# DLRM interaction tower on one core: 512-sample steps, ten tables picked by one-hot matmul, seven of them through a ring from DRAM

## What was changed

A step has 512 samples (four tiles), so there are four; the layers still run on units of 256. Ten tables are picked rather than eight, at 512 columns, and the gathers fall from 19 to 17 for each tile. The halves of three tables stay in SBUF; those of the other seven are saved to DRAM in the first step and read back, 1 MB each, in each later step, through a ring of two slots. The one-hot buffer holds one table, handed over chunk by chunk, and the gathered rows have a ring of ten slots of four features. The features of four samples lie tight (108 columns, before 4 x 32 with padding), each bank of products is evicted by one copy of 108 x 864, and the scratch holds all 27 x 27 products, written and read for each tile on its own. Loops are unrolled. The diff, cut to its core:

```diff
-STEP = 256
+STEP = 512
 STEPS = BATCH // STEP
 TILES = STEP // 128
-NP = 8
-PICK_ROWS, PICK_PART = 1000, 125
-PICK_CHUNKS = PICK_ROWS // PICK_PART
+ALL_TILES = STEPS * TILES
+NP = 10
+PICK_ROWS = 1000
+PICK_CHUNKS = -(-PICK_ROWS // 128)
+LAST_ROWS = PICK_ROWS - (PICK_CHUNKS - 1) * 128
 PICKED = [f for f in range(FEATURES) if ROWS[f] == PICK_ROWS][:NP]
...
+RESIDENT = [2, 5, 8]
+STREAMED = [n for n in range(NP) if n not in RESIDENT]
+RING = 2
+STAGES = 6
+PIDS_RING = 4
...
+UNIT_TILES = 2
+UNIT = UNIT_TILES * 128
+UNITS = BATCH // UNIT
...
+ROW_SLOTS = 10
...
+def step_order(s):
+    t = TILES * s
+    picks = [("pick", s, n) for n in range(NP)]
+    out = []
+    early = turns(t)
+    if s > 0:
+        a, b = 2 * s - 2, 2 * s - 1
+        out += prods_of(t - 1)
+        out += woven(layers(a), early[:3], 2)
+        out += picks[:1] + early[3:] + [("y", a, 0)]
+        picks = picks[1:]
+        out += picks[:2] + woven(picks[2:], turns(t + 1), 1)
+    else:
+        out += picks[:2] + woven(picks[2:], early + turns(t + 1)[:2], 1) + turns(t + 1)[2:]
+    out += woven(prods_of(t), turns(t + 2)[:3], 2) + woven(prods_of(t + 1), turns(t + 2)[3:], 1)
+    if s > 0:
+        out += woven(layers(b), turns(t + 3)[:2], 2) + prods_of(t + 2)[:1] + [("y", b, 0)] + prods_of(t + 2)[1:]
+        out += turns(t + 3)[2:] if s < STEPS - 1 else []
+    else:
+        out += prods_of(t + 2) + turns(t + 3)
+    if s == STEPS - 1:
+        a = 2 * s
+        out += layers(a)[:2] + turns(t + 3)[2:3] + layers(a)[2:4] + turns(t + 3)[3:4] + layers(a)[4:] + turns(t + 3)[4:]
+        out += prods_of(t + 3)[:1] + [("y", a, 0)] + prods_of(t + 3)[1:]
+        out += [("last", c, 0) for c in range(KC1)]
+        out += layers(a + 1)[NC1:] + [("y", a + 1, 0)]
+    return out
...
-        gids_all = sb("gids_all", [128, STEPS, TILES * NG], i32)
-        gids = [sb(f"gids{p}", [128, TILES * NG], i32) for p in range(2)]
-        rows = sb("rows", [128, 2, TILES, NG * DIM], fp32)
-        features = sb("features", [128, TILES, GROUPS, QUADS, SLOT_PAD], fp32)
-        pids = sb("pids", [128, NP, STEP], i32)
-        onehot = sb("onehot", [128, 2, PICK_CHUNKS, STEP], f32r)
-        halves = sb("halves", [128, NP, HALVES, PICK_CHUNKS * DIM], f32r)
-        products = sb("products", [128, FEATURES, COLS], fp32)
-        x1 = sb("x1", [128, KC1, STEP], fp32)
-        x1_half = [sb(f"x1_half{h}", [128, KC1, STEP], f32r) for h in range(HALVES)]
+        gids = sb("gids", [128, STEPS, TILES * NG], i32)
+        rows = sb("rows", [128, ROW_SLOTS, TURN_WIDTH * DIM], fp32)
+        features = sb("features", [128, TILES, GROUPS, FEATURES, QUADS], fp32)
+        pids = sb("pids", [128, PIDS_RING, STEP], i32)
+        onehot = sb("onehot", [128, PICK_CHUNKS, STEP], f32r)
+        halves = sb("halves", [128, len(RESIDENT) + RING, PICK_CHUNKS, HALVES, DIM], f32r)
+        products = [sb(f"products{n}", [128, QUADS, FEATURES, GROUPS], fp32) for n in range(2)]
...
+        def slot_of(s, n):
+            if n in RESIDENT:
+                return RESIDENT.index(n)
+            return len(RESIDENT) + passing(s, n) % RING
...
+        def write_scratch(queue, tile):
+            for g in range(QUADS):
+                dst = scratch[tile % TILES, g, 0:FEATURES * FEATURES, :].rearrange("(i j) m -> i j m", i=FEATURES)
+                queue.dma_start(dst, products[tile % 2][g:PROD_ROWS:QUADS, g, :, :]).then_inc(scratch_written, 16)
+        def read_scratch(queue, tile, c, loaded):
+            by_quad = scratch[tile % TILES, :, :, :].rearrange("g f m -> g (f m)")
+            one_on = (FEATURES + 1) * GROUPS
+            for part, first, n in PAIR_READS[c]:
+                src = by_quad[:, first * GROUPS:first * GROUPS + n * one_on]
+                src = src.rearrange("g (i x) -> i g x", i=n)[:, :, 0:GROUPS]
+                dst = x1[part:part + n, 1 + c, :].rearrange("d (g t m) -> d g t m", g=QUADS, t=UNIT_TILES)
+                queue.dma_start(dst[:, :, tile % UNIT_TILES, :], src).then_inc(loaded, 16)
...
+            for tile in range(ALL_TILES):
+                s, t = divmod(tile, TILES)
+                for g, f in enumerate(GATHERED):
+                    i, j = divmod(g, TURN_WIDTH)
+                    q = tile * TURNS + i
+                    if j == 0 and q >= ROW_SLOTS:
+                        pool.wait_ge(turned_full, q - ROW_SLOTS + 1)
+                    pool.indirect_dma_start(
+                        rows[:, q % ROW_SLOTS, j * DIM:(j + 1) * DIM], None, tables[f][:, :],
+                        bass.IndirectOffsetOnAxis(ap=gids[:, s, t * NG + g:t * NG + g + 1], axis=0),
+                    ).then_inc(gathered[q % ROW_SLOTS], 16)
...
+            for n in range(NP):
+                sp.wait_ge(low_ready, n + 1)
+                if n + STAGES < NP:
+                    load_table(n + STAGES)
+                if n in STREAMED:
+                    z = passing(0, n)
+                    sp.dma_start(saved[z, :, :, :, :], halves[:, slot_of(0, n), :, :, :].bitcast(fp32)
+                                 ).then_inc(halves_saved[z % RING], 16)
...
+            def load_pids(g):
+                s, n = divmod(g, NP)
+                act.dma_start(pids[:, g % PIDS_RING, :], pick_ids[s, n, :].partition_broadcast(128)
+                              ).then_inc(pids_loaded[g % PIDS_RING], 16)
...
+                act.wait_ge(table_loaded[n % STAGES], 32 * (n // STAGES + 1))
                 if n == 0:
+                    act.wait_ge(padded, 1)
+                if n in STREAMED and passing(0, n) >= RING:
+                    z = passing(0, n) - RING
+                    act.wait_ge(halves_saved[z % RING], 16 * (z // RING + 1))
+                    act.wait_ge(shared_full, PLACE["pick", 0, STREAMED[z]] + 1)
+                slot = slot_of(0, n)
+                nc.scalar.copy(halves[:, slot, 0:PICK_CHUNKS - 1, 0, :], staged[n % STAGES][:, 0:PICK_CHUNKS - 1, :])
+                nc.scalar.copy(halves[0:LAST_ROWS, slot, PICK_CHUNKS - 1, 0, :],
+                               staged[n % STAGES][0:LAST_ROWS, PICK_CHUNKS - 1, :]).then_inc(high_ready, 1)
+            def load_halves(z):
+                if z - RING < len(STREAMED):
+                    act.wait_ge(halves_saved[z % RING], 16 * ((z - RING) // RING + 1))
+                j = z - len(STREAMED)
+                if j < len(STREAMED):
+                    act.wait_ge(halves_saved[j % RING], 16 * (j // RING + 1))
+                act.dma_start(halves[:, len(RESIDENT) + z % RING, :, :, :].bitcast(fp32), saved[z % len(STREAMED), :, :, :, :]
+                              ).then_inc(halves_loaded[z % RING], 16)
...
+                    dst = features[:, :, :, NG + n, :].rearrange("d t m g -> d (t m) g")
+                    nc.scalar.copy(dst, bank[:, :].rearrange("d (g x) -> d x g", g=QUADS)).then_inc(shared_free, 1)
+                    if s * NP + n + PIDS_RING < STEPS * NP:
+                        load_pids(s * NP + n + PIDS_RING)
+                    if n in STREAMED and len(STREAMED) <= passing(s, n) + RING < STEPS * len(STREAMED):
+                        load_halves(passing(s, n) + RING)
...
-            def copy_products(s, q, kind):
-                t, u = divmod(q, USES)
-                if q == 0 and first(s):
-                    act.wait_ge(padded, 1)
-                elif q == 0:
-                    act.wait_ge(scratch_written, s * 32)
-                act.wait_ge(prods_full, s * (TILES * USES) + q + 1)
-                if kind == CLOSING:
-                    dst, m0 = tile_block(products, FEATURES, [t]), GROUPS_PER_USE * u
-                else:
-                    dst, m0 = products, t * GROUPS + GROUPS_PER_USE * u
-                for g in range(QUADS):
-                    quad = slice(SLOT_PAD * g, min(SLOT_PAD * (g + 1), PROD_ROWS))
-                    last = nc.scalar.copy(dst[quad, :, m0:m0 + GROUPS_PER_USE],
-                                          prods[q % 2][quad, :, FEATURES * g:FEATURES * (g + 1)]
-                                          .rearrange("p m j -> p j m"))
-                last.then_inc(prods_free, 1)
-                if kind == CLOSING and q == TILES * USES - 1:
-                    act.wait_ge(prods_free, STEPS * (TILES * USES))
-                    act.wait_ge(pairs_loaded, s * (16 * PAIR_LOADS))
-                    write_scratch(act, [t], last_scratch_written)
+            def copy_products(tile, u):
+                q = tile * USES + u
+                if u == 0 and tile == 0:
+                    act.wait_ge(low_ready, NP)
+                elif u == 0 and tile >= 2:
+                    act.wait_ge(scratch_written, (tile - 1) * (16 * QUADS))
+                act.wait_ge(prods_full, q + 1)
+                m0 = GROUPS_PER_USE * u
+                nc.scalar.copy(products[tile % 2][0:PROD_ROWS, :, :, m0:m0 + GROUPS_PER_USE],
+                               prods[q % 2][0:PROD_ROWS, :, 0:PROD_ROWS].rearrange("p m (j g) -> p g j m", g=QUADS)
```

(187 more changed lines are left out.)

387 lines of the change are left out of this document (135 added, 252 removed).

## The computation

```python
e = jnp.stack([tbl_0[ids[:, 0]], ..., tbl_26[ids[:, 26]]], axis=1)          # 2048 x 27 x 128
interactions = jnp.einsum('bfd,bgd->bfg', e, e).reshape(B, 27 * 27)
z = jnp.concatenate([r_bottom_mlp_out, interactions[:, TRIL_IDX]], axis=1)  # 128 + 351 columns
h = jnp.concatenate([z, r_bottom_mlp_out], axis=1)                          # 607 columns
h = jnp.maximum(h @ W_top1 + b_top1, 0.0)                                   # 607 x 512
h = jnp.maximum(h @ W_top2 + b_top2, 0.0)                                   # 512 x 256
return h @ W_top3                                                           # 256 x 1
```

## The kernel as it stood

| what | value |
|---|---|
| time, median of 3 runs | 428.61 us (427.63 to 429.13) |
| the profiled execution: time, span | 428.45 us, 426.6 us |
| PE busy | 367.4 us, 86% of the span, 2880 instructions |
| PEld busy | 348.9 us, 82% |
| POOL busy | 302.1 us, 71%, 329 instructions |
| DVE, ACT busy | 203.7 us and 194.5 us |
| DMA | 49.14 MB, 115 GB/s on average, 222 GB/s in the busiest of 40 slices |
| chain that ended last | POOL 67%, issue 23%, PE 7% of the span |
| mean granted TensorE clock | 0.968 of full speed |

### One profiled run, no edit

One profiled execution on the slowest core, in us unless ns is written; L12 is line 12 of the kernel. 1 busy time (PEld: TensorE's weight loads), 2 busy tenths in 40 slices (PEclk: granted clock), 3 DMA queues, 4 the chain that ended last, 5 costly groups with the idle time before them and its releaser, 6 DMA issues.

```text
span 426.6 us, 7991 instructions
## 1 busy us (share of the span) xinstructions
PE 367.4 (86%) x2880; PEld 348.9 (82%) x2880; DVE 203.7 (48%) x619; ACT 194.5 (46%) x465; POOL 302.1 (71%) x329
## 2 busy tenths in 40 slices
PE   0506898999999799999998899969999999867997
PEld 0506798989898799989997899869999999867885
DVE  6266654870469005960489007940289107930030
ACT  1122566437453356437453555426453645334623
POOL 5777777777777777777777777777777777774220
PEclk9967899999999899999999999999999999998999
DMA  6655362651253322641264224442153414421310
GB/s 191 186 169 169 99 222 63 199 158 55 57 191 101 132 55 65 207 157 50 56 202 129 95 57 138 136 148 55 49 193 88 145 50 152 124 68 38 120 38 0
DMA packets 30635, 49.14 MB, mean 115 GB/s; under 512 B 19047, under 2 KB 21065, under 8 KB 29584
## 3 DMA queue, kind: packets, MB, share of 16 engines
q1 hardware_dynamic: 19311, 27.53, 18.4%
q0 software_dynamic: 10048, 20.07, 18.3%
q10 hardware_dynamic: 1248, 1.18, 0.9%
HBM read 38.26 MB, written 10.49 MB: 114 GB/s over the span
## 4 chain that ended last, share of the span: by engine, by line
POOL 67%; issue 23%; PE 7%; DMA 1%; ACT 1%; POOLq 1%; ACTq 0%; DVE 0%
POOL rows L313 66%; PE prods L733 3%; PE shared L682 2%; PE prods L651 1%; PE shared L651 1%; DMA rows<-in_tbl,gids 1%; DMA gids_all<-in_gather_ids 1%; ACTq L263 0%; POOL gids L324 0%; PE shared L705 0%; PE turned L717 0%; POOLq L322 0%; ACT products L488 0%; ACT hid L456 0%; DVE weighted L582 0%
## 5 line engine op out<-in xcount | busy, mean ns | idle before, releaser
L313 POOL DMA_INDIRECT rows<-in_tbl,gids x304 | 293.4, 965 | 92.3 <-issue 91.3
L597 DVE TENSOR_SCALAR onehot<-pids,row_id 125x256 fp32r<-125x256 int32 x512 | 160.3, 388 | 29.2 <-PE shared L641 25.5
L641 PE MATMUL shared<-onehot,halves 125*128 125x256 f32 x1024 | 142.4, 294 | 32.8 <-ACT features L453 16.7
L641 PEld LDWEIGHTS shared<-onehot,halves 125*128 125x128 f32 x1024 | 130.6, 197 | 39.5 <-ACT features L453 17.8
L733 PEld LDWEIGHTS prods<-features 128*123 128x123 f32 x1024 | 117.9, 194 | 7.0 <-issue 4.8
L733 PE MATMUL prods<-features 128*123 128x108 f32 x1024 | 120.6, 279 | 2.9 <-ACT features L471 1.7
L488 ACT COPY products<-prods 32x216 f32<-32x216 f32 (+1 forms) x256 | 84.4, 330 | 53.3 <-PE prods L733 51.1
L453 ACT COPY features<-shared 128x256 f32<-128x256 f32 x64 | 39.1, 611 | 79.5 <-PE shared L641 78.0
L578 DVE TENSOR_SCALAR weighted<-hid,w_sb 128x256 f32<-128x256 f32 x8 | 2.8, 352 | 131.1 <-ACT hid L458 131.1
L717 PE MATMUL turned<-ident,rows 128*128 128x128 f32 x304 | 47.3, 276 | 18.1 <-DMA rows<-in_tbl,gids 18.1
L471 ACT COPY features<-turned 128x512 f32<-128x512 f32 (+1 forms) x80 | 46.3, 580 | 17.3 <-PE turned L717 17.2
(11 more groups left out here) (25 smaller groups left out, 50.4 us busy)
## 6 DMA issues: line engine op xcount, KB each, us to landing
pids<-in_pick_ids SPq DMA_DIRECT2D x8, 1024.0 KB
scratch<-products SPq DMA_DIRECT2D x7, 864.0 KB, 3.7
rows<-in_tbl,gids POOLq DMA_INDIRECT x304, 2.5
rows<-in_tbl SPq DMA_DIRECT2D x8, 500.0 KB
scratch<-products SPq DMA_DIRECT2D x7, 416.0 KB, 4.5
x<-scratch SPq DMA_DIRECT2D x84, 27.0 KB
x<-in_bottom_t SPq DMA_DIRECT2D x8, 128.0 KB
hid<-in_w_pairs SPq DMA_DIRECT2D x3, 234.0 KB
```

The source lines that it names most:

```text
L313: pool.indirect_dma_start(rows[:, par, t, g * DIM:(g + 1) * DIM], None, tables[f][:, :], bass.IndirectOffsetOnAxis(ap=gids[par][:, t * NG ...
L597: last = nc.vector.tensor_scalar(onehot[0:PICK_PART, (par * NP + n) % 2, c, :], pids[0:PICK_PART, n, :], row_id[0:PICK_PART, c:c + 1], Non ...
L641: last = nc.tensor.matmul(dst, halves[0:PICK_PART, n, half, c * DIM:(c + 1) * DIM], onehot[0:PICK_PART, (par * NP + n) % 2, c, :], start=( ...
```

## On the chip

The kernel now needs 6.2% more time.

The changed kernel took 454.42 us (median, 452.96 to 456.05) against 428.12 us of the kernel before on the same chip (427.24 to 429.13): a ratio of 1.0615, with a 95% interval of 1.0567 to 1.0662. It is slower by about 26 us. The profiled execution has a span of 454.2 us.

What follows compares the result with a forecast made beforehand. With POOL's gathers down to about 344 us, PE was to bound the kernel: 367 us of work plus 40 of opening, tail and exchange of banks gives 407. It predicted 408 us, range 393 to 438, with 0.71 for faster.

Steps and rivals of the forecast that it cites:

- The waits for gathered rows go.: PE's idle time: the 18.1 us waiting for gathered rows before would go, with POOL off the end.
- the pitch of before: POOL's gathers: about 1.26 us each, as in the kernel before, so 272 take about 344 us.
- About 30 us of opening idle.: PE before its first products: about 30 us of opening, long since ten tables must be split and saved.
- PE's work stays near 367 us.: PE's whole span: picks 146 us for ten tables against 142.4 for eight, transposes some 5 us less.
- forecast at 228 ns, from layer-two matmuls: PE's picks: a 512-column matmul takes about 228 ns, like layer two's (29.2 us over 128); 640 take 146 us.
- 10 to 15 us of tail and exchange of banks.: Beside PE's work and the opening: 10 to 15 us for the tail and exchange of banks.
- The named rivals: DVE's one-hots too slow, or ring loads late: the end near 438 us; chance of slower 0.24.
- one-hots of 0.6 us: Rival on DVE: a table takes 4.8 us, PE waits over 1 us in each of 40 picks; near 438 us.
- reloads that come late: Rival on DMA: 1 MB ring loads, two in flight beside the gathers, come late; near 438 us.
- as forecast from the cast (430): DVE's one-hots at 512 columns: pitch from 313 to about 430 ns, 3.4 us a table, just enough for PE.

## Looking back

### Why the kernel became slower, and the forecast of 408 us missed

**The main cause.** In the opening, DVE splits each picked table (two subtractions) and builds its one-hots (eight instructions). Each table's work is a stretch without a gap, from 38 us on the stretches run together, and in them POOL's gathers were held: six issues took 3.7 to 14.7 us in place of 0.94, 29 us lost. All later work of PE stood behind the rows of the first four tiles. With DVE's subtractions taken out (the low half written by ACT as a copy of the high one) and all DMA traffic kept, the kernel took 429.1 us against 454.4, and the products of the fourth tile began at 96.7 us against 123.7. With two subtractions made one, over all 128 partitions, it took 440.2 us, and they began at 110.4. The start of that tile and the end of the kernel moved together each time. The time that POOL lost moves with them: summed over the 68 gathers of the first four tiles, the issues took 31 us more than 0.944 us each in the changed kernel, 18 us with one subtraction, and 4 us with none.

The Trainium skill, GPSIMD Engine Reference, section "Key points", says that GpSimd shares its SBUF interfaces with VectorE and meets contention with VectorE instructions that have two SBUF inputs or run in a 2-port mode. The trace agrees for subtractions, which have two inputs from SBUF: with them gone, so were the long issues. It adds that the hold can last through a whole stretch that follows (14.72 us), and that beside one-hots alone, 9.85 us in a row, no gather took over 1.24 us. Whether the one-hots run in a 2-port mode no trace here shows.

**"The waits for gathered rows go."** This is the step that failed. The forecast took 272 gathers at the pitch of before, 344 us, and so had POOL off the end. PE's wait for gathered rows rose from 18.1 to 31.6 us, since POOL lost 29 us in the first 58. The forecast read the pitch from a kernel whose longest issue was 1.98 us and took it for a constant; it put what DVE's longer, denser opening does to POOL at nothing, without a reason. The hold is 25 of the 46 us between the forecast and the measured time; the other 21 lie in PE's work and in the tail, below.

**"About 30 us of opening idle."** PE idled 48.2 us of the first 123.7 us. Without the subtractions that hold POOL it is 96.7 - 70.1 = 26.6 us: the term was right but for the hold.

**"PE's work stays near 367 us."** It came to 379.1 us, and 374.4 without the subtractions. A pick's matmul of 512 columns was forecast at 228 ns, from layer-two matmuls; it took 160.2 / 640 = 250 ns. In the three later steps it was 115.4 / 480 = 241 ns, at a granted clock of 0.99 of full speed, and in the opening 44.7 / 160 = 280 ns. There two tables' picks that came after 6.1 and 11.4 us of idle time of PE took 6.09 and 5.96 us for 16 matmuls, against 3.9 later; the granted clock in their first 2.5 and 3.1 us was 0.50, the lower level of 1.2 GHz. But the first three tables' picks ran at a granted clock of 1.00 and still took 13.16 us for 48, 274 ns each, so the clock is not all of it, and what slowed those is not shown.

**"10 to 15 us of tail and exchange of banks."** This term was too small by more than half. PE idled 10.1 us in the middle and 16.9 in the closing, 27 in all, and nearly the same without the hold (29.0). Before, it idled 5.0 us from 389 us to the end. In the closing of the changed kernel PE waits twice for the layers' inputs, 4.5 and 6.9 us, because nothing is left to do during the round trip of the products through DRAM. The sum: 407 us + 18 of opening + 15 of tail (27 against 12) + 12 of PE work is 452, near the span of 454.2.

**The named rivals did not happen.** They were one-hots of 0.6 us, for which PE would wait, and reloads that come late. DVE kept up: a one-hot took 139.7 / 320 = 437 ns, as forecast from the cast (430), not 600. No wait for the 1 MB reloads shows in the profile; they landed in 8.3 us (median). The saves of the seven tables to DRAM were not it either: with one of the seven left the kernel took 454.1 us, and a gather still took 10.35 us with the DMA engines busy 0.24 of the time.

**No gain even without the hold.** With the hold gone the kernel takes what the kernel before took, 429.1 us (ratio 1.0027, interval 0.9989 to 1.0065). The steady state passed from POOL to PE, whose work did not shrink (374.4 against 367.4 us): ten tables at 512 columns cost more than eight at 256 (157.6 against 142.4 us), and the tight groups' cheaper products (107.1 against 120.6 us) pay most of that back, a saving that the forecast did not count. What PE idles less in the opening and the middle it idles more in the closing.

What stays open is the exact condition of the hold: two subtractions, the second over 104 partitions, held far more than one over 128 (longest issues 14.72 and 4.79 us), and with one over 125 no issue took over 2.42 us. Four subtractions over 128 x 256 ahead of one-hots held a gather for 5.24 us in one kernel and none in another. Which of partitions, order, length and the moment of the issue decides was not tried. The price of 512-byte table rows by themselves was not measured either.

### What to carry to other kernels

When POOL issues gathers, count DVE's two-input instructions that run beside it, and above all stretches in which they are followed without a gap by other DVE work: look for gather issues far above the median, and compare where they end with where DVE's stretch ends. Before blaming a full DMA, find the same wait in a stretch where the DMA engines are idle. And when a change takes work from the bounding engine, add up the next one for the whole span, opening and closing too: here PE had as much to do as before.

### What the runs showed that was not expected

- A gather's issue can take 14.72 us beside a stretch of DVE's work. Of the six long issues of the changed kernel four ended 0.11 to 0.13 us after the last one-hot of a table, and two 0.82 and 0.83 us after DVE's work had stopped.
- The kernels with transfers over 125 partitions moved less: with tables, saves and reloads in that form the changed kernel took 573.5 us, and the first 60 us ran at 170 GB/s against 306 over 128 partitions. The Trainium skill, DMA: Bandwidth & Descriptors, section "Why a DMA increments its semaphore by 16 and not by 1", says that a DMA is spread over the largest number of engines, up to 16, that divides the slowest dimension of both its source and its destination; worked out from it, as an estimate, 125 would give 5 engines and 128 all 16. The rates measured agree in direction; how many engines a transfer used was not read from a trace.
- Seven writes of 1 MB over 125 partitions in the opening of the kernel before cost 27 us. The waits that rose are those for the loads of tables and weights issued behind them.
